# Attention and routed experts on one core: where the last batch's eight row sends stand in GpSimd's order

## The chip, the cores and the metric

The kernel runs on one core of a Trainium2 chip. The metric is the device time of one execution in microseconds, as the median over repeated executions. The core has five engines with a program order each: TensorE (PE, with its weight loads as PEld), VectorE (DVE), ScalarE (ACT), GpSimd (POOL) and SyncE (SP). They meet only at semaphores. DMAs are issued here by SP, ACT and POOL and run beside the engines.

## The reference

Four batches of 512 rows of 256 numbers pass a cross-attention with a residual, and then a feed-forward layer of eight experts, of which each row uses its best two.

```python
def reference(x, ctx_768, Wq, bq, Wk, bk, Wv, bv, Wr, W1, b1, W2, b2):
    n = layernorm(x)
    q, k, v = n @ Wq + bq, ctx_768 @ Wk + bk, ctx_768 @ Wv + bv
    x = x + softmax(q @ k.T / sqrt(256)) @ v          # per batch, 512 x 512 scores
    n = layernorm(x)
    top_v, top_i = top_k(softmax(n @ Wr.T), 2)        # two of eight experts for a row
    top_v = top_v / sum(top_v)
    for e in range(8):
        w_e = sum(where(top_i == e, top_v, 0))
        h = gelu(n @ W1[e].T + b1[e])                 # 256 -> 1024
        x = x + (h @ W2[e].T + b2[e]) * w_e           # 1024 -> 256
    return x
```

## The kernel before

**Two stages.** The first stage does attention and routing, batch after batch, and prepares the expert weights. The second works through 24 expert tiles. A tile is a block of rows that all go to one expert: 128 rows (one half) or 256 rows (two halves, a pair).

**How rows get to their expert.** `rows` is a buffer in device memory with a region for each expert. For every batch, POOL sends the normalised rows there with indirect DMAs (`send_rows`, the DMA is L523): four DMAs of 128 rows for each row's first expert (k = 0) and four for its second (k = 1), so eight sends for a batch. Each adds 16 to the semaphore `sent[b % 2]`. The sends of batch 3, the last, wait for `gate_ready`, which DVE sets with the row places of that batch (L1329).

**The tiles in order.** Tiles 0 and 1 are halves that hold rows of batches 0 and 1 (`MINI` = 2). Tiles 2 to 5 are pairs with rows of batches 0 to 2. From tile 6 on (`FIRST_LATE` = 6) the tiles are late ones: eleven pairs and seven halves, which may hold rows of any batch, the last included.

**What one tile does.** SP loads its rows (`load_rows`: a transposing DMA into `xT`, L429, and a small DMA into `xm`, L431). PE multiplies by the first weights (`hidden`, L799, 48 matmuls for a tile), ACT applies gelu (L1036), DVE splits the result into a high and a low half-precision part (`split`, L1686 and L1688), PE multiplies by the second weights (`second`, L817, 24 matmuls for each half), DVE scales and gates each half (`result`, L1709 and L1713, which sets `y_ready`), and POOL adds the half to the output with an indirect DMA (`scatter`, the DMA is L555, counted by the semaphore `added`). PE runs `hidden` of tile t+1 ahead of `second` of tile t.

**What SP waits for before a load.** `load_rows(t)` waits until `hidden(t-2)` has read the buffer of `xT` (L423), and, for t of 4 and more, until the scatters of the tiles up to t-4 have landed (L426), since they read `xm`. Ahead of the loads of the late tiles SP waits for the table of late tiles and for all sends of all batches (L451 to 453):

```python
            sp.wait_ge(tables_ready, 3)
            for i in range(2):
                sp.wait_ge(sent[i], 16 * QT * 4)
            for t in range(FIRST_LATE, NTILES):
                load_rows(t)
```

The first load after this is that of tile 6.

**What DVE does around it.** In its loop over tiles (from L1737) DVE begins turn t with the last half of tile t-1, then splits tile t+1, then does the first half of tile t. At the end of turn 3 it also works out the table of late tiles (`late_rows`, L1474 to L1489, which sets `tables_ready` to 3). So the second half of tile 3 follows `late_rows`.

**What POOL does around it.** Its order is written out by hand: the scatter of tile 0, the eight sends of batch 3, then the scatters of tiles 1 to 23. The first half of a tile waits for `added` too, so that its predecessors have landed; a second half waits for its `y_ready` alone.

Of the kernel before, what the change touches and what calls it, by code (L numbers as in the profile page):

```python
# [29 lines left out]
B, LQ, D = 4, 512, 256  # L30
# [5 lines left out]
QT = LQ // P  # L36
# [22 lines left out]
MINI = -(-((B - 2) * LQ - FIRST_E * (P - 1)) // P)  # L59
# [6 lines left out]
FIRST_LATE = MINI + EARLY  # L66
# [19 lines left out]
def is_pair(t):  # L86
    return TILES[t] < EARLY + PAIRS


def halves(t):  # L90
    return 2 if is_pair(t) else 1
# [48 lines left out]
def build(nc, x, ctxT, WqT, bq, WkT, WvB, WrT, W1T, b1, W2T, b2, rows, out):  # L140
    uses = projection_order()
    with ExitStack() as ctx:
# [318 lines left out]
        @block.gpsimd  # L461
        def _(pool):
            nc.gpsimd.memset(busy[:], 1.0).then_inc(busy_set, 1)
            nc.gpsimd.memset(ident[:], 0.0).then_inc(prep, 1)
            nc.gpsimd.memset(ones[:], 1.0).then_inc(prep, 1)
            nc.gpsimd.memset(send[0][:], 0.0).then_inc(prep, 1)
            nc.gpsimd.memset(ones32[:], 1.0)
            nc.gpsimd.memset(half[:], -0.5)
            nc.gpsimd.memset(euler[:], math.e)
            nc.gpsimd.memset(none[:], 0.0)  # L470
            nc.gpsimd.memset(again[:], 0.0)
            nc.gpsimd.memset(sq[:], 0.0)
            nc.gpsimd.memset(warm[:], 0.0)
            nc.gpsimd.memset(slot_min[:, PAIRS:LATE], float(PAIRS))
            nc.gpsimd.memset(slot_wide[:, 0:PAIRS], float(TR))
            nc.gpsimd.memset(slot_wide[:, PAIRS:LATE], float(P))

            exact = dict(allow_small_or_imprecise_dtypes=True)
            nc.gpsimd.iota(spare[:], pattern=[[P, 2]], base=N, channel_multiplier=1).then_inc(prep, 1)
            pool.wait_ge(prep, 4)  # L480
            nc.gpsimd.tensor_copy(send[0][:, 0:2, ROW - 1:ROW].bitcast(I32),
                                  spare[:].unsqueeze(2)).then_inc(prep, 1)
            nc.gpsimd.affine_select(out=ident[:], in_=ident[:], compare_op=ALU.not_equal, fill=1.0, base=0,
                                    pattern=[[-1, P]], channel_multiplier=1)

            nc.gpsimd.affine_select(out=before[:], in_=ones[:], compare_op=ALU.is_gt, fill=0.0, base=0,
                                    pattern=[[1, P]], channel_multiplier=-1)
            nc.gpsimd.iota(rank8[:], pattern=[[0, QT], [-1, E]], base=E, channel_multiplier=0, **exact)
            nc.gpsimd.iota(token[:], pattern=[[P, NT]], base=0, channel_multiplier=1)
            nc.gpsimd.iota(slot_no[:], pattern=[[1, EARLY]], base=0, channel_multiplier=0, **exact)  # L490
            nc.gpsimd.iota(slot_row[:], pattern=[[TR, EARLY]], base=0, channel_multiplier=0, **exact)
            nc.gpsimd.iota(slot_min[:, 0:PAIRS], pattern=[[1, PAIRS]], base=0, channel_multiplier=0, **exact)
            nc.gpsimd.iota(slot_add[:], pattern=[[1, LATE]], base=0, channel_multiplier=0, **exact)
            nc.gpsimd.iota(expert_no[:], pattern=[[1, E]], base=0, channel_multiplier=0, **exact)
            nc.gpsimd.iota(seg_no[:], pattern=[[1, SEG]], base=0, channel_multiplier=0, **exact)
            nc.gpsimd.iota(lane[:], pattern=[[P, 2]], base=0, channel_multiplier=1, **exact)
            nc.gpsimd.iota(base[:], pattern=[[REGION, E]], base=TR, channel_multiplier=0, **exact).then_inc(consts, 1)

            pool.wait_ge(consts, 1)

            roots = [0]

            def rsqrt(which, b, var, done):

                pool.wait_ge(var, b + 1)
                roots[0] += 1
                nc.gpsimd.tensor_scalar(vare[:, which, b * QT:(b + 1) * QT], mv[:, which, b * QT:(b + 1) * QT, 1],  # L507
                                        EPS, None, ALU.add).then_inc(eps_added, 1)
                pool.wait_ge(eps_added, roots[0])
                nc.gpsimd.tensor_tensor(rstd[:, which, b * QT:(b + 1) * QT], vare[:, which, b * QT:(b + 1) * QT],  # L510
                                        half[:, b * QT:(b + 1) * QT], ALU.pow).then_inc(done, 1)

            def second_over_first(b):

                pool.wait_ge(gap_ready, b + 1)
                nc.gpsimd.tensor_tensor(ratio[:], euler[:], gap[:], ALU.pow).then_inc(ratio_ready, 1)

            def send_rows(b, k, tiles=range(QT)):

                pool.wait_ge(gate_ready, b + 1)  # L520
                pool.wait_ge(row_split, 2 * (b + 1))
                for q in tiles:
                    pool.indirect_dma_start(out=rows, out_offset=bass.IndirectOffsetOnAxis(ap=place[:, b, k, q:q + 1], axis=0),  # L523
                                            in_=send[b % 2][:, q, :], in_offset=None).then_inc(sent[b % 2], 16)


            rsqrt(0, 0, ln_var, ln_rstd)
            for b in range(B):
                last = b == B - 1
                if not last:  # L530
                    rsqrt(0, b + 1, ln_var, ln_rstd)
                if not b:
                    pool.wait_ge(prep, 5)
                    for e in range(E):
                        pool.dma_start(rows[e * REGION:e * REGION + TR, :].rearrange("(h p) d -> p h d", p=P),
                                       send[0][:, 0:2, :]).then_inc(pads_set, 16)
                    pool.dma_start(out[N:N + TR, :].rearrange("(h p) d -> p h d", p=P),
                                   send[0][:, 0:2, 0:D]).then_inc(spare_set, 16)
                if b:
                    second_over_first(b - 1)  # L540
                    send_rows(b - 1, 0)
                if not last:
                    rsqrt(1, b, ln2_var, ln2_rstd)
                if b:
                    send_rows(b - 1, 1)
            rsqrt(1, B - 1, ln2_var, ln2_rstd)

            def scatter(t):

                for r in range(halves(t)):  # L550
                    pool.wait_ge(y_ready, BEFORE[t] + r + 1)
                    if r == 0:

                        pool.wait_ge(added, 16 * (BEFORE[t] + r))
                    pool.indirect_dma_start(out=out, out_offset=bass.IndirectOffsetOnAxis(  # L555
                                                ap=xm[:, t % MB, r, META - 1:META].bitcast(I32), axis=0),
                                            in_=y2[:, t % 2, r, :], in_offset=None, compute_op=ALU.add).then_inc(added, 16)


            second_over_first(B - 1)  # L560
            pool.wait_ge(stored, 16 * (B - 1))
            pool.wait_ge(spare_set, 16)
            scatter(0)
            send_rows(B - 1, 0)
            send_rows(B - 1, 1)
            for t in range(1, FIRST_LATE):
                scatter(t)

            pool.wait_ge(stored, 16 * B)
            for t in range(FIRST_LATE, NTILES):  # L570
                scatter(t)

        @block.tensor
        def _(pe):
# [1230 lines left out]
```

## Time and profile before

| | |
|---|---|
| median of 3 runs | 363.17 us (363.09 to 364.07) |
| the profiled execution | 362.01 us |
| its span, first to last instruction | 360.3 us |
| PE busy | 333.1 us, 92% of the span |
| DVE, ACT, POOL busy | 256.9, 188.7, 125.6 us |
| mean granted TensorE clock | 0.983 of full speed |

The span is what the trace shows. The 1.71 us around it are not in the trace. A matmul's busy time overlaps that of its neighbours, so the pace of PE is read from starts, not from the busy share. "Idle before" names what ended an engine's wait.

### The profile page before, as it was taken

The numbers are of one execution on the slowest core, as the hardware profiler recorded it, in microseconds if no ns is written. First come the engines' busy times: TensorE is split into PE (matmuls) and PEld (weight loads), VectorE is DVE, ScalarE is ACT, GpSimd is POOL, SyncE is SP. The second block draws the span as 40 slices with busy tenths as digits, with TensorE's granted clock in tenths as the row PEclk, the third lists the DMA queues.
The fourth block names the chain that finished last, engine by engine and source line by source line (L and its number), as shares of the span: only waits on it lengthen the run. The fifth ranks groups of instructions, "written<-read, shape, count | busy, mean of one in ns | idle before, by whom it ended". The sixth has DMA issues, their size and how long they took to land.

```text
span 360.3 us, 8736 instructions
## 1 busy us (share of the span) xinstructions
PE 333.1 (92%) x2658; PEld 269.3 (75%) x2659; DVE 256.9 (71%) x712; ACT 188.7 (52%) x333; POOL 125.6 (35%) x132
## 2 busy tenths in 40 slices
PE   8999988989988995999999999999999999999970
PEld 4556756646666674788788888889888898989860
DVE  3259578867969878989898766567676675767650
ACT  2489768877896885073244443335334344535400
POOL 6017114174155183047433333331313224231322
PEclk9999999999999999899999999999999999999995
DMA  7997955374567442833544643233423342343212
GB/s 233 371 317 239 318 163 176 109 240 132 204 215 222 124 136 59 163 60 108 70 64 61 61 61 46 46 49 50 54 46 52 51 65 36 56 51 57 31 16 29
DMA packets 51112, 41.82 MB, mean 116 GB/s; under 512 B 28541, under 2 KB 46526, under 8 KB 50942
## 3 DMA queue, kind: packets, MB, share of 16 engines
q1 hardware_dynamic: 40798, 27.36, 28.0%
q0 software_dynamic: 7872, 11.77, 18.2%
q10 hardware_dynamic: 2400, 2.13, 1.9%
q8 instruction: 26, 0.43, 0.5%
q14 instruction: 16, 0.13, 0.1%
HBM read 22.28 MB, written 13.86 MB: 100 GB/s over the span
## 4 chain that ended last, share of the span: by engine, by line
PE 66%; POOL 13%; issue 12%; DVE 3%; DMA 2%; ACT 1%; POOLq 1%; SPq 0%; DVEq 0%; ACTq 0%
PE o_ps L817 24%; PE s_ps L799 12%; PE t_ps L799 11%; POOL rows L523 8%; PE o_ps L663 4%; PE proj L631 4%; PE s_ps L644 3%; POOL rstd L510 2%; PE o_ps L577 2%; POOL vare L507 1%; PE t_ps L654 1%; PE proj L610 1%; DMA out<-y,xm 1%; PE proj L618 1%; PE proj L678 1%
## 5 line engine op out<-in xcount | busy, mean ns | idle before, releaser
L555 POOL DMA_INDIRECT out<-y,xm x39 | 61.6, 1579 | 123.8 <-DVE y L1713 112.6
L817 PE MATMUL o_ps<-w2h,gh 128*128 x312 | 85.6, 274 | 2.7 <-DVE gl L1688 2.6
L817 PE MATMUL o_ps<-w2h,gl 128*128 x312 | 85.6, 274 | 0.0
L817 PE MATMUL o_ps<-w2l,gh 128*128 x312 | 85.6, 274 | 0.0
L1036 ACT ACTIVATE g<-s_ps,b_sb,down 128x256 f32<-128x256 f32 (+1 forms) x100 | 45.4, 520 | 74.3 <-PE s_ps L799 72.5
L1686 DVE TENSOR_SCALAR gh<-g,up 128x512 f16<-128x512 f32 x78 | 38.5, 494 | 34.7 <-ACT g L1036 33.5
L1036 ACT ACTIVATE g<-t_ps,b_sb,down 128x256 f32<-128x256 f32 (+1 forms) x92 | 42.3, 528 | 37.9 <-PE t_ps L799 37.9
L1688 DVE SCALAR_TENSOR_TENSOR gl<-g,up,gh 128x512 f16<-128x512 f32 x78 | 58.7, 752 | 2.8
L799 PE MATMUL s_ps<-xT,w1h 128*128 128x256 f16 (+1 forms) x400 | 51.1, 252 | 0.7 <-DMA xT<-rows 0.7
L799 PE MATMUL t_ps<-xT,w1h 128*128 128x256 f16 (+1 forms) x368 | 48.5, 254 | 0.8 <-issue 0.8
L523 POOL DMA_INDIRECT rows<-send,place x32 | 34.1, 1065 | 33.6 <-DVE place L1329 25.3
L799 PEld LDWEIGHTS s_ps<-xT,w1h 128*128 x400 | 34.1, 98 | 5.4 <-issue 1.2
L817 PEld LDWEIGHTS o_ps<-w2h,gh 128*128 128x128 f16 x312 | 30.7, 98 | 7.6 <-issue 3.1
L799 PEld LDWEIGHTS t_ps<-xT,w1h 128*128 x368 | 32.1, 98 | 4.9 <-issue 1.0
L799 PE MATMUL s_ps<-xT,w1l 128*128 128x256 f16 (+1 forms) x200 | 34.1, 251 | 0.0
L817 PEld LDWEIGHTS o_ps<-w2l,gh 128*128 128x128 f16 x312 | 30.7, 98 | 3.8
L817 PEld LDWEIGHTS o_ps<-w2h,gl 128*128 128x128 f16 x312 | 30.7, 98 | 3.6
L799 PE MATMUL t_ps<-xT,w1l 128*128 128x256 f16 (+1 forms) x184 | 31.7, 254 | 0.0
L663 PE MATMUL o_ps<-v_sb,probsT 128*128 128x256 f32 x128 | 30.3, 383 | 0.0
L1709 DVE SCALAR_TENSOR_TENSOR y<-o_ps,undo,b_sb 128x256 f32<-128x256 f32 x39 | 18.9, 484 | 14.9 <-PE o_ps L817 9.5
L663 PEld LDWEIGHTS o_ps<-v_sb,probsT 128*128 128x128 f32 x128 | 23.4, 190 | 3.2 <-issue 0.5
L1218 DVE SCALAR_TENSOR_TENSOR w1l<-staged,up,w1h 128x1024 f16<-128x1024 f32 x14 | 17.6, 1276 | 4.4 <-ACT w1h L906 4.4
(230 smaller groups left out, 492.2 us busy)
## 6 DMA issues: line engine op xcount, KB each, us to landing
staged<-W2T SPq DMA_DIRECT2D x8, 1024.0 KB, 5.9
staged<-W1T SPq DMA_DIRECT2D x7, 1024.0 KB, 6.4
rows<-send POOLq DMA_DIRECT2D x8, 260.0 KB, 4.2
x_own<-x SPq DMA_DIRECT2D x2, 512.0 KB, 4.9
w2l<-W1T SPq DMA_DIRECT2D x1, 1024.0 KB, 10.8
out<-x_own ACTq DMA_DIRECT2D x2, 512.0 KB, 4.1
b_sb<-b SPq DMA_DIRECT2D x1, 1024.0 KB, 4.9
out<-y,xm POOLq DMA_INDIRECT x39, 3.9
```

The source lines that it names most:

```text
L523: pool.indirect_dma_start(out=rows, out_offset=bass.IndirectOffsetOnAxis(ap=place[:, b, k, q:q + 1], axis=0), in_=send[b % 2][:, q, :], in ...
L555: pool.indirect_dma_start(out=out, out_offset=bass.IndirectOffsetOnAxis(ap=xm[:, t % MB, r, META - 1:META].bitcast(I32), axis=0), in_=y2[: ...
L631: i = nc.tensor.matmul(bank[0:PART[c], 0:LQ], a_sb[:, t, c * P:c * P + PART[c]], normT[:, t, :], start=(t == 0), stop=(t == DC - 1))
L644: i = nc.tensor.matmul(s_ps[n % 2][:, 0:LK], qT[0:PART[c], c, q * P:(q + 1) * P], ctx_sb[b % 2][0:PART[c], c, :], start=(c == 0), stop=(c ...
L663: i = nc.tensor.matmul(o_ps[n % 2][:, 0:D], probsT[:, n % 2, k, :], v_sb[:, k, :], start=(k == 0), stop=(k == KT - 1))
L799: i = nc.tensor.matmul(h_ps[group % 4][:, to:to + width(t)], w[:, bass.ds(e, 1), at:at + P].rearrange("p a n -> p (a n)"), xT[:, t % XB, x ...
L817: i = nc.tensor.matmul(y_ps[n % 2][:, 0:D], l[:, t % 2, m, r * P:(r + 1) * P], w[:, bass.ds(e, 1), m * D:(m + 1) * D].rearrange("p a n -> ...
L1036: i = nc.scalar.activation(g[:, m, 0:width(t)], h_ps[group % 4][:, at:at + width(t)], ACT.Gelu, bias=b1_sb[:, bass.ds(e, 1), m:m + 1].rear ...
L1218: i = nc.vector.scalar_tensor_tensor(out=lo[:, n], in0=stages[STAGE[u]][:, n], scalar=up[:, u, 0:1].bitcast(F32), in1=hi[:, n], op0=ALU.mu ...
L1686: nc.vector.tensor_scalar(gh[:, t % 2, m, n], g[:, m, n], by, None, ALU.mult).then_inc(g_high, 1)
L1688: nc.vector.scalar_tensor_tensor(out=gl[:, t % 2, m, n], in0=g[:, m, n], scalar=by, in1=gh[:, t % 2, m, n], op0=ALU.mult, op1=ALU.subtract ...
L1709: nc.vector.scalar_tensor_tensor(out=y1[:, r, :], in0=y_ps[(BEFORE[t] + r) % 2][:, 0:D], scalar=undo[:, bass.ds(e, 1)], in1=b2_sb[:, bass. ...
```

## The change

The eight sends of batch 3 no longer stand in one row between the scatters of tile 0 and tile 1. Two stand behind tile 0's scatter, two behind tile 1's, and one behind each half of tiles 2 and 3. `send_rows` and `scatter` are given the DMAs and the halves that they issue; the waits in them are as before. Nothing changes on the other engines: PE, DVE, ACT and SP have the same instructions with the same waits in the same order.

```diff
-            scatter(0)
-            send_rows(B - 1, 0)
-            send_rows(B - 1, 1)
-            for t in range(1, FIRST_LATE):
-                scatter(t)
+            scatter(0, range(1))
+            send_rows(B - 1, 0, range(0, 2))
+            scatter(1, range(1))
+            send_rows(B - 1, 0, range(2, QT))
+            scatter(MINI, range(0, 1))
+            send_rows(B - 1, 1, range(0, 1))
...
+            scatter(MINI + 1, range(1, 2))
+            send_rows(B - 1, 1, range(3, QT))
+            for t in range(MINI + 2, FIRST_LATE):
+                scatter(t, range(halves(t)))
```

On POOL, from the last batch's `ratio` on (`rows<-send,place` is a send, `out<-y,xm` a scatter, x is the count), this stood in the kernel before:

```order
L516 TENSOR_TENSOR ratio<-euler,gap 128x4 [waits gap_ready]
L555 DMA out<-y,xm 2304x256 [waits y_ready,added,spare_set,stored]
L523 DMA rows<-send,place 18432x260 [waits row_split,gate_ready]
L523 DMA rows<-send,place 18432x260 x3
L523 DMA rows<-send,place 18432x260 [waits row_split,gate_ready]
L523 DMA rows<-send,place 18432x260 x3
L555 DMA out<-y,xm 2304x256 [waits added,y_ready] x2
```

All eight sends stood ahead of tile 1's scatter, which is the first of the last two. On POOL at the same place there stands now, up to the first half of tile 2:

```order
L516 TENSOR_TENSOR ratio<-euler,gap 128x4 [waits gap_ready]
L555 DMA out<-y,xm 2304x256 [waits y_ready,added,spare_set,stored]
L523 DMA rows<-send,place 18432x260 [waits row_split,gate_ready]
L523 DMA rows<-send,place 18432x260
L555 DMA out<-y,xm 2304x256 [waits added,y_ready]
L523 DMA rows<-send,place 18432x260 [waits row_split,gate_ready]
L523 DMA rows<-send,place 18432x260
L555 DMA out<-y,xm 2304x256 [waits added,y_ready]
```

Tile 1's scatter has moved ahead of six sends. On POOL a little later, from the second half of tile 2 to the first half of tile 4, there stands now:

```order
L555 DMA out<-y,xm 2304x256 [waits y_ready]
L523 DMA rows<-send,place 18432x260 [waits row_split,gate_ready]
L555 DMA out<-y,xm 2304x256 [waits added,y_ready]
L523 DMA rows<-send,place 18432x260 [waits row_split,gate_ready]
L555 DMA out<-y,xm 2304x256 [waits y_ready]
L523 DMA rows<-send,place 18432x260 [waits row_split,gate_ready]
L555 DMA out<-y,xm 2304x256 [waits added,y_ready]
```

The last send, the eighth, has moved behind the scatter of the second half of tile 3. On SP the load of tile 6 has these waits, in both kernels (`sent1` counts the sends of batches 1 and 3):

```order
L428 TENSOR_LOAD row_of [waits h_full,sent1,added,sent0,tables_ready]
L428 ISA x2
L429 ISA
L429 DMA_TRANSPOSE xT<-rows 128x4x256
L431 ISA
L431 DMA xm<-rows 128x2x4
```

Nothing moved here: the load waited for all eight sends before and does so now.

## Rows read from the trace of the kernel before

**Rows 1.** The page: shares by engine of the chain that ended last.
```profile
PE 66%; POOL 13%; issue 12%; DVE 3%; DMA 2%; ACT 1%; POOLq 1%; SPq 0%; DVEq 0%; ACTq 0%
```
**Rows 2.** That chain in order of time: start us, us, what.
```profile
1.39 5.87 PE o_ps L577 x14
...
170.47 3.78 DMA out<-y,xm
...
175.01 3.15 DMA xT<-rows
...
178.28 2.94 PE s_ps L799 x24
...
183.84 5.24 PE o_ps L817 x48
189.08 2.67 PE s_ps L799 x24
```
**Rows 3.** POOL in order of time: start us, us, operation, idle before and releaser.
```profile
160.23 1.01 POOL L523 DMA_INDIRECT rows<-send,place  x1 [4.71 <-DVE place L1329]
161.54 1.02 POOL L523 DMA_INDIRECT rows<-send,place  x1 [0.30 <-issue]
...
169.20 0.96 POOL L523 DMA_INDIRECT rows<-send,place  x1 [0.30 <-issue]
...
184.83 1.55 POOL L555 DMA_INDIRECT out<-y,xm  x1 [0.38 <-DVE y L1713]
```
**Rows 4.** PE in order of time, columns as for POOL.
```profile
144.07 0.37 PE L817 MATMUL o_ps<-w2h,gh 128*128 x1 [2.56 <-DVE gl L1688]
...
147.99 1.85 PE L678 MATMUL proj<-wr_sb,normT 128*128 128x8 f32 x16
149.91 1.24 PE L709 MATMUL s_ps<-busy 128*128 128x512 bf16 x5
...
177.28 0.27 PE L817 MATMUL o_ps<-w2h,gl 128*128 x1
```
**Rows 5.** SP's own waits: waited for, us in total, times, longest.
```profile
SPq L428 <- DVE row_of L1489: 1.8, 1, 1.8
```
**Rows 6.** SP in order of time: the load of tile 6.
```profile
184.65 1.26 SPq L429 DMA_TRANSPOSE xT<-rows  x1
```
**Rows 7.** DVE in order of time, columns as for POOL.
```profile
161.38 0.35 DVE L1713 TENSOR_SCALAR y<-y,gates 128x256 f32<-128x256 f32 x1
...
180.01 0.35 DVE L1713 TENSOR_SCALAR y<-y,gates 128x256 f32<-128x256 f32 x1
180.28 0.17 DVE L1474 COPY seg_end<-nextrow 128x16 f32<-128x16 f32 x1
...
184.20 0.35 DVE L1713 TENSOR_SCALAR y<-y,gates 128x256 f32<-128x256 f32 x1
184.98 0.48 DVE L1686 TENSOR_SCALAR gh<-g,up 128x512 f16<-128x512 f32 x1 [0.43 <-issue]
185.50 0.75 DVE L1688 SCALAR_TENSOR_TENSOR gl<-g,up,gh 128x512 f16<-128x512 f32 x1
```
**Rows 8.** The eight sends of batch 3 by line (ns, min/median/max), and their landing.
```profile
L523 POOL DMA_INDIRECT rows<-send,place x8: 959/963/1025, 160.2 to 169.2; - x8
...
DMA to landing us min/median/max: 2.4/2.5/3.4
```
**Rows 9.** The 24 transposing loads (line L429): landing.
```profile
DMA to landing us min/median/max: 2.5/3.2/4.7
```
**Rows 10.** Stretches: us; PE, PEld, DVE, ACT, POOL busy (count); PEclk; DMA; GB/s.
```profile
141.50:143.00 1.50, 0.01 (x1) 0.00 (x0) 1.50 (x3) 0.70 (x2) 0.00 (x0) 1.00 0.00 0
143.00:143.50 0.50, 0.00 (x0) 0.00 (x0) 0.46 (x2) 0.00 (x0) 0.00 (x0) 0.86 0.00 0
...
144.00:146.50 2.50, 2.43 (x12) 1.79 (x13) 2.46 (x4) 0.00 (x0) 0.00 (x0) 0.50 0.89 338
```
**Rows 11.** All scatters by line (ns, min/median/max).
```profile
L555 POOL DMA_INDIRECT out<-y,xm x39: 1548/1550/1807, 153.9 to 352.2; - x39
```

More of the change, by code:

```diff
@@ L516, in second_over_first, with send_rows @@
                 nc.gpsimd.tensor_tensor(ratio[:], euler[:], gap[:], ALU.pow).then_inc(ratio_ready, 1)
-            def send_rows(b, k, tiles=range(QT)):
+            def send_rows(b, k, tiles):
                 pool.wait_ge(gate_ready, b + 1)
@@ L540, in _ @@
                     second_over_first(b - 1)
-                    send_rows(b - 1, 0)
+                    send_rows(b - 1, 0, range(QT))
                 if not last:
@@ L544, in _, with scatter @@
                 if b:
-                    send_rows(b - 1, 1)
+                    send_rows(b - 1, 1, range(QT))
             rsqrt(1, B - 1, ln2_var, ln2_rstd)
-            def scatter(t):
-                for r in range(halves(t)):
+            def scatter(t, rows_of):
+                for r in rows_of:
                     pool.wait_ge(y_ready, BEFORE[t] + r + 1)
@@ L562, in _ @@
             pool.wait_ge(spare_set, 16)
-            scatter(0)
-            send_rows(B - 1, 0)
-            send_rows(B - 1, 1)
-            for t in range(1, FIRST_LATE):
-                scatter(t)
+            scatter(0, range(1))
[4 more added lines that the diff above has]
+            send_rows(B - 1, 1, range(0, 1))
+            scatter(MINI, range(1, 2))
+            send_rows(B - 1, 1, range(1, 2))
+            scatter(MINI + 1, range(0, 1))
+            send_rows(B - 1, 1, range(2, 3))
+            scatter(MINI + 1, range(1, 2))
+            send_rows(B - 1, 1, range(3, QT))
+            for t in range(MINI + 2, FIRST_LATE):
+                scatter(t, range(halves(t)))
             pool.wait_ge(stored, 16 * B)
             for t in range(FIRST_LATE, NTILES):
-                scatter(t)
+                scatter(t, range(halves(t)))
         @block.tensor
```

## The prediction

> **What bounds the kernel now.** I read the page's chain first, then that chain in order of time, then the engines in order of time around it. PE holds 66% of the chain, POOL 13% and "issue" 12% [rows 1]. In order of time, from tile 5 on the chain is PE alone, back to back to the last tile. Ahead of that it leaves PE once: it runs through the eight sends on POOL, the landing of tile 1's scatter, the load of tile 5 and so into PE at 178.28 [rows 2, 3]. So whatever delays a start of `hidden` in the second stage by some time delays the end by the same time, since PE has no slack behind it to win it back; and the sends stand at the very place where the chain enters PE.
>
> The stall in that place is small. The last matmul ahead of it starts at 177.28 [rows 4]. The 48 matmuls of two halves take 5.24 us [rows 2], which is 0.11 us from start to start, so PE was free at 177.39. It began `hidden(5)` at 178.28, because the rows of tile 5 landed at 175.01 + 3.15 = 178.16 [rows 2]. That is 0.89 us lost. The load started so late because it waits for tile 1's scatter, which started at 170.47 and landed at 174.25 [rows 2], behind eight sends that POOL issued from 160.23 on, 1.28 us apart [rows 3].
>
> The next load, that of tile 6, is the one that waits for all eight sends. In this trace the sends are no matter there: the last was issued at 169.20 and landed some 2.5 us later [rows 3, 8], and SP's wait ended with DVE's `row_of` [rows 5], so that the load started at 184.65 [rows 6]. With the median landing of 3.2 us [rows 9] its rows were there at 187.85, and PE took them at 189.08 without a stall [rows 2].
>
> **The change part by part.** It adds and removes no work. POOL still issues eight sends and the same scatters; the sends' waits for `gate_ready` and `row_split` were fulfilled at the first of them and cost nothing later.
>
> *What goes: tile 1's wait.* Tile 1's second result is there at 161.38 + 0.35 = 161.73 [rows 7]. With two sends ahead in place of eight, its scatter starts when the second has been issued: 161.54 + 1.02 + the gap of 0.30 = 162.86 [rows 3]. That is 170.47 - 162.86 = 7.6 us sooner, and the load of tile 5 lands that much sooner, long before 177.39. The stall of 0.89 us goes, and `hidden(5)` starts at 177.39.
>
> *What comes: the eighth send's wait.* The eighth send now stands behind the scatter of the second half of tile 3. POOL issues that scatter at 184.83, as soon as DVE's result at 184.20 is finished [rows 3, 7]. This result doesn't move: DVE works without a pause from the first half of tile 3 (180.01) through the table of late tiles (from 180.28) to it [rows 7], and neither waits for POOL here. The seventh send does no harm: it follows the first half of tile 3, whose result is ready at 180.36 [rows 7], so with the same 0.28 us to POOL's start, 1.55 for the scatter, 0.30 and 0.96 it is out by 183.45, before 184.83. Then, step by step:
> - the scatter of 184.83 holds POOL 1.55 us [rows 3]: 186.38
> - the gap between two issues, 0.30 [rows 3]: the eighth send starts at 186.68
> - it lands 2.5 us later [rows 8]: 189.18
> - SP needs from a landing to the start of a transposing load what it needed for tile 5, 175.01 - 174.25 = 0.76 [rows 2]: 189.94
> - the load of tile 6 lands after 3.15, as tile 5's did [rows 2]: 193.09
> - PE starts 0.13 later, as in 178.28 against 178.15 (the load's start and its 3.15 give 178.16, rounded) [rows 2]: `hidden(6)` at 193.22.
>
> PE is ready for `hidden(6)` at 177.39 + 2 x 5.24 = 187.87 (48 matmuls of `hidden(5)` and 48 of `second(4)`, all 256 columns wide, by the 5.24 us of rows 2). It stands idle for 5.35 us, in order, with `second(5)` queued behind `hidden(6)`; ACT and DVE have nothing of tile 6 to do meanwhile and finish tile 5. Against before, `hidden(6)` starts 193.22 - 189.08 = 4.14 us later. The 0.89 us won ahead of it are inside this difference: PE only arrives sooner at the new wait.
>
> *What the idle time does to the clock.* The trace has one long idle time of PE near the second stage. PE had done its last work at 141.5; the granted clock was 1.00 until 143, 0.86 on average in the half microsecond behind that, and 0.50 (the lower level, 1.2 GHz) from 144.0 to 146.5, although PE was busy again from 144.07 on [rows 4, 10]. The 24 matmuls of that start took 147.99 - 144.07 = 3.92 us in place of 5.24 / 2 = 2.62 [rows 2, 4], so the clock cost 1.30 us. An idle time of 5.35 us is twice that one, so I expect the clock to fall again. The bounds: nothing, if it doesn't fall, and about 2.4 us, from the program's first 14 matmuls of 512 columns, which took 5.87 us [rows 2] where five later ones took 1.24 [rows 4], so 14 would take 3.5. I take 1.30, the nearest row, with an idle time in the middle of work.
>
> *Sum.* 4.14 + 1.30 = 5.44 us. The profiled execution took 362.01 (span 360.3 and 1.71 around it), so by its own time the changed kernel takes 367.45. The median of the runs is 1.16 us above that execution; on it the sum gives 363.17 + 5.44 = 368.6.
>
> The other terms' bounds: the send's landing was 2.4 to 3.4 [rows 8], so -0.1 to +0.9; the load's landing 2.5 to 4.7 [rows 9], so -0.65 to +1.55. With the clock's 0 to 2.4 all low ends give 4.14 - 0.75 = 3.4 us (366.6), all high ends 4.14 + 0.9 + 1.55 + 2.4 = 9.0 us (372.2).
>
> One thing could stretch the issue itself. Two halves of `split` ran on DVE under the scatter of 184.83 (184.98 and 185.50), and this scatter took 1.55 us, as the median of all 39 did [rows 3, 7, 11]; so DVE's work of this kind costs POOL's issue nothing that the rows show. The Trainium skill says otherwise in "SBUF — State Buffer", section "Who interferes with whom": VectorE in a two-port mode holds the port pair that it shares with GpSimd for a whole instruction, and GpSimd, which must write the DMA's descriptors through it, is fully blocked. By that rule the eighth send, which also falls under a `split`, could wait out one of its instructions, 0.75 us at most [rows 7], and the sum would be 6.2 us.
>
> **The rivals.**
> - *The stall without the fall of the clock.* For it: at 177.39 to 178.28 PE idled too and went on at full pace. Against it: that was a sixth of the idle time expected here. Price 4.14 us: 367.3.
> - *Not slower: the sends still come in time, and the removed stall is the whole effect.* Place: the load of tile 6. For `hidden(6)` to start at 187.87, the eighth send must have landed by 187.87 - 0.13 - 3.15 - 0.76 = 183.83; up to 185.04 it would be even with before. For it: the sends landed 13 us before their need in the old order [rows 3, 6, 8]. Against it: the scatter ahead of the send isn't even issued by then, as its result ends at 184.55. Were that result taken before the table of late tiles, 3.9 us sooner (184.20 against 180.28 [rows 7]), the send would land at 185.26, still too late for any gain. Price -0.89 us: 362.3, which is within 0.3%.
> - *The issue is held up, too.* POOL's eighth send waits out an instruction of `split` that DVE has under way, 0.75 us at most [rows 7]: 5.44 + 0.75 = 6.2 us, 369.4. Against it stands the scatter of 1.55 us under the same work.
> - *The load and the send land slowly together.* The send shares a queue with the scatter issued 1.85 us ahead of it, and the load follows at once. With 3.4 and 4.7 us the sum is 5.44 + 2.45 = 7.9 us: 371.1. For it: such values are in the rows. Against it: 4.7 is the largest of 24.
>
> That the change doesn't do what it says is excluded by the order of POOL's instructions.
>
> **How the numbers follow.** The forecast has 0.76, the stall at full clock 0.07, the case without a loss 0.07, the held issue 0.04, the slow landings 0.06. The time is that of the forecast, 368.6. The range goes from 366.6, the sum of the low ends, to 370.6, the forecast with 2.0 us more, which takes in either the clock's upper end (369.7) or both a slower send and the held issue. It leaves out the slow landings, the case without a loss and a little of the forecast's own spread. About 0.3%, 1.1 us, is what a measurement of this kernel can tell from no change. Every case but one is slower by more than that: 0.93. Of the 0.07 without a loss, 0.05 are within 0.3%, and 0.02 are left for a gain beyond it that I have no mechanism for.
>
> **What would show it.** Right: `hidden(5)` follows the matmul ahead of it without a wait; tile 1's scatter starts near 162.9; the eighth send starts near 186.7; SP's wait ahead of the load of tile 6 ends with a send and not with `row_of`; PE has an idle time of about 5.3 us ahead of `hidden(6)`, ended by the load; the granted clock is 0.50 for a few microseconds around that start. Wrong: if the load of tile 6 starts near 184.65, the step of the eighth send falls; if PE idles but the matmuls behind go at full pace, the clock's term falls; if PE loses time in other places of the second stage, the claim that nothing else moves does.

## The result and the profile after

The changed kernel takes 369.43 us (median of 8 runs, 368.05 to 369.71) against 363.16 us (8 runs, 362.16 to 364.07). The ratio is 1.0164, 95% interval 1.0145 to 1.0183: slower by about 6 us. The forecast was 368.6 us in a range of 366.6 to 370.6. The profiled execution took 367.59 us with a span of 365.9 us, 5.6 us above the span before.

| | before | after |
|---|---|---|
| span | 360.3 | 365.9 |
| PE busy | 333.1 (92%) | 333.9 (91%) |
| share of the chain: PE, DMA | 66%, 2% | 60%, 5% |
| start of `hidden(5)` | 178.28 | 177.28 |
| start of `hidden(6)` | 189.08 | 193.12 |

All line numbers of PE, DVE and ACT are 9 higher in the changed kernel; POOL's and SP's are the same. POOL in order of time, after (start us, us, operation, idle before and releaser), to be held against [rows 3]:

```profile
159.86 1.01 POOL L523 DMA_INDIRECT rows<-send,place  x1 [4.82 <-DVE place L1338]
161.18 1.02 POOL L523 DMA_INDIRECT rows<-send,place  x1 [0.30 <-issue]
162.50 1.59 POOL L555 DMA_INDIRECT out<-y,xm  x1 [0.30 <-issue]
...
182.31 0.99 POOL L523 DMA_INDIRECT rows<-send,place  x1 [0.30 <-issue]
184.62 1.56 POOL L555 DMA_INDIRECT out<-y,xm  x1 [1.32 <-DVE y L1722]
186.49 0.98 POOL L523 DMA_INDIRECT rows<-send,place  x1 [0.30 <-issue]
```

Tile 1's scatter is issued at 162.50 in place of 170.47. The last send of the batch is issued at 186.49 in place of 169.20, since POOL waited 1.32 us for DVE before the scatter ahead of it. SP's own waits after, from 170 to 200 us (waited for, us in total, times, longest), against [rows 5]:

```profile
SPq L423 <- DMA rows<-send,place: 18.6, 1, 18.6
```

SP now waits for a send, 18.6 us in one piece; its wait for DVE's `row_of` is gone. The chain in order of time, after (start us, us, what):

```profile
186.49 2.54 DMA rows<-send,place
...
189.83 3.15 DMA xT<-rows
192.98 0.14 issue
193.12 4.08 PE s_ps L808 x24
197.20 2.62 PE t_ps L808 x24
199.82 5.24 PE o_ps L826 x48
205.06 2.62 PE s_ps L808 x24
```

The chain enters PE at tile 6 now, no longer at tile 5 as in [rows 2]. PE in order of time at the two places, after:

```profile
177.17 0.27 PE L826 MATMUL o_ps<-w2h,gl 128*128 x1
177.28 0.60 PE L808 MATMUL s_ps<-xT,w1h 128*128 128x256 f16 x4
...
193.12 1.03 PE L808 MATMUL s_ps<-xT,w1h 128*128 128x256 f16 x4 [5.19 <-DMA xT<-rows]
```

`hidden(5)` follows the matmul ahead of it without a wait, and `hidden(6)` has waited 5.19 us. The stretches around it, after (us; busy time of PE, PEld, DVE, ACT, POOL with counts; PEclk; DMA; GB/s):

```profile
191.00:192.00 1.00, 0.00 (x0) 0.00 (x0) 0.93 (x4) 0.00 (x0) 0.24 (x1) 1.00 0.69 148
192.00:193.00 1.00, 0.00 (x0) 0.00 (x0) 0.27 (x1) 0.00 (x0) 1.00 (x1) 0.69 0.64 117
193.00:194.00 1.00, 0.88 (x5) 0.69 (x6) 0.00 (x0) 0.00 (x0) 0.70 (x2) 0.50 0.14 16
194.00:195.00 1.00, 1.00 (x6) 0.70 (x5) 0.00 (x0) 0.00 (x0) 1.00 (x1) 0.50 0.83 140
195.00:196.00 1.00, 1.00 (x8) 0.76 (x6) 0.00 (x0) 0.00 (x0) 0.19 (x1) 0.60 1.21 203
```

The granted clock (the column before the last two) fell while PE was idle. It was 0.50, 1.2 GHz, until 195 us and 0.60 on average in the microsecond behind that, so `hidden(6)` began at half pace. Its first 24 matmuls took 4.08 us; before they took 2.67 [rows 2].

The account: `hidden(6)` starts 193.12 - 189.08 = 4.04 us later, and its first part takes 4.08 - 2.67 = 1.41 us more. That is 5.45 of the 5.6 us by which the spans differ. Behind it PE waits for nothing to the end in both kernels, so nothing is won back.

### The profile page after: what moved, and what is told of

Same layout as the page of the kernel before. It is cut to its first block, busy times and chain, and to the rows that moved or that the text cites. A ratio compares the mean times of both kernels' runs of the same rounds, so it can differ in the third digit from the quotient of the medians.

```text
span 365.9 us, 8740 instructions
## 1 busy us (share of the span) xinstructions
PE 333.9 (91%) x2658; PEld 270.1 (74%) x2659; DVE 257.1 (70%) x712; ACT 188.7 (52%) x333; POOL 124.9 (34%) x132
## 4 chain that ended last, share of the span: by engine, by line
PE 60%; issue 14%; POOL 13%; DMA 5%; DVE 3%; ACT 1%; SPq 1%; POOLq 1%; DVEq 0%; ACTq 0%
PE o_ps L826 23%; PE s_ps L808 11%; PE t_ps L808 10%; POOL rows L523 7%; PE o_ps L672 4%; PE proj L640 4%; PE s_ps L653 3%; DMA out<-y,xm 2%; POOL rstd L510 2%; POOL out L555 2%; DMA w1l<-WvB 1%; POOL vare L507 1%; PE proj L619 1%; PE t_ps L663 1%; PE proj L627 1%
## 5 line engine op out<-in xcount | busy, mean ns | idle before, releaser
L555 POOL DMA_INDIRECT out<-y,xm x39 | 60.7, 1556 | 130.5 <-DVE y L1722 127.0
L808 PE MATMUL s_ps<-xT,w1h 128*128 128x256 f16 (+1 forms) x400 | 51.9, 255 | 5.2 <-DMA xT<-rows 5.2
```

Of the source, the lines that this page charges most:

```text
L808: i = nc.tensor.matmul(h_ps[group % 4][:, to:to + width(t)], w[:, bass.ds(e, 1), at:at + P].rearrange("p a n -> p (a n)"), xT[:, t % XB, x ...
```

## The experiments

The kernel before ran again beside every group; its medians there were 363.26 (22 runs), 363.17 (11) and 362.99 (15). The theory: the landing of the eighth send sets the load of tile 6, the end moves with the start of `hidden(6)`, and the clock adds its own term. The rival: it is the taking of turns between sends and scatters that costs.

### The eighth send one scatter sooner (pair_tile3)

```diff
             scatter(MINI + 1, range(0, 1))
-            send_rows(B - 1, 1, range(2, 3))
+            send_rows(B - 1, 1, range(2, 4))
             scatter(MINI + 1, range(1, 2))
-            send_rows(B - 1, 1, range(3, QT))
```

> The changed kernel with one step undone: the eighth send stands with the seventh behind the first half of tile 3, ahead of the scatter of its second half. Theory (the landing of the eighth send sets the load of tile 6, and the end moves with it): the eighth send starts near 183.6 us instead of 186.49, lands near 186.1, the load of tile 6 starts near 186.9 and hidden(6) near 190.2, 1.1 us later than in the kernel before and 2.9 us earlier than in the changed one; PE is idle 2.4 us there, and the clock costs 0 to 1.5 us. Median 364.3 to 365.8. Rival (it is the spreading itself that costs: single issues between scatters, with longer landings): one place fewer of seven, so about as slow as the changed kernel, 368.5 to 369.5.

Measured: 365.84 us (8 runs), ratio 1.0072, interval 1.0051 to 1.0092, which is 2.6 us above the kernel before. The chain in order of time:

```profile
183.81 2.58 DMA rows<-send,place
...
187.21 3.78 DMA xT<-rows
190.99 0.14 issue
191.12 2.81 PE s_ps L807 x24
```

The send moved 2.68 us ahead and the median 3.6 us, so the theory holds and the rival falls, by which five places for the sends in place of six (not seven, as the expectation has it) would change little. By the spans of the two profiles it is 3.1 us: `hidden(6)` starts 2.00 us sooner, and what comes behind its start is 1.1 us shorter. The number was missed a little, 365.84 against an upper end of 365.8: the load landed in 3.78 us, not in 3.15, and `hidden(6)` started at 191.12, not at 190.2. In this profile PE idled 2.91 us ahead of it and the clock didn't fall there (2.81 us for the 24 matmuls).

### Four places, but the last three sends behind tile 2 (three_tile2)

```diff
             scatter(MINI, range(1, 2))
-            send_rows(B - 1, 1, range(1, 2))
-            scatter(MINI + 1, range(0, 1))
-            send_rows(B - 1, 1, range(2, 3))
-            scatter(MINI + 1, range(1, 2))
-            send_rows(B - 1, 1, range(3, QT))
-            for t in range(MINI + 2, FIRST_LATE):
+            send_rows(B - 1, 1, range(1, 4))
+            for t in range(MINI + 1, FIRST_LATE):
```

> The last three sends stand together behind the second half of tile 2; the sends are still in four places. Theory: the eighth send starts near 177.6 and lands near 180.1, before the table of late tiles is done, so the load of tile 6 is set by row_of again, near 184.4; tile 1's scatter is as early as in the changed kernel, so hidden(5) starts without a stall and hidden(6) 0.9 to 1.2 us earlier than in the kernel before. Median 362.0 to 362.6, 0.6 to 1.2 us below the kernel before. Rival (spreading costs): between the two kernels, some 366.

Measured: 361.71 us (7 runs), ratio 0.9962, interval 0.9940 to 0.9983. It is faster than the kernel before, by about 1.4 us, and a little below the 362.0 to 362.6 that were expected. SP's own waits from 170 to 200 us:

```profile
SPq L428 <- DVE row_of L1494: 3.3, 1, 3.3
```

The load of tile 6 hangs on DVE's table again, as in [rows 5]. Taking turns in four places costs nothing that can be seen: the rival falls.

### Only tile 1's scatter moved (six_tile1)

```diff
             scatter(1, range(0, 1))
-            send_rows(B - 1, 0, range(2, QT))
-            scatter(MINI, range(0, 1))
-            send_rows(B - 1, 1, range(0, 1))
...
-            for t in range(MINI + 2, FIRST_LATE):
+            send_rows(B - 1, 0, range(2, 4))
+            send_rows(B - 1, 1, range(0, 4))
+            for t in range(MINI, FIRST_LATE):
```

> Only the scatter of tile 1 is moved: it stands behind two sends, and the other six sends stand in a row behind it. Theory: as with the last three behind tile 2, the stall of 0.89 us ahead of hidden(5) goes and nothing comes in its place: 362.0 to 362.6. The scatters of tile 2 start up to 3 us later than in the changed kernel, which nobody waits for. Rival (spreading costs in proportion to the places): two places, so between 363 and 365. A second rival (the removed stall gives nothing, because hidden(6) waits for row_of and its load anyway): 363.2, hidden(6) at 189.1.

Measured: 361.83 us (12 runs), ratio 0.9966, interval 0.9950 to 0.9981, and the same as with three sends behind tile 2. This too is a little below what was expected. POOL in order of time:

```profile
171.10 1.06 POOL L523 DMA_INDIRECT rows<-send,place  x1 [0.30 <-issue]
172.47 1.72 POOL L555 DMA_INDIRECT out<-y,xm  x1 [0.30 <-issue]
174.49 1.85 POOL L555 DMA_INDIRECT out<-y,xm  x1 [0.30 <-issue]
```

The scatters of tile 2 came late, behind the sends, and nobody waited for them. The chain in order of time is PE from before 160 us on:

```profile
172.49 5.24 PE o_ps L819 x48
177.73 2.62 PE s_ps L801 x24
...
188.21 2.62 PE s_ps L801 x24
```

`hidden(5)` starts where `second(3)` ends (172.49 + 5.24 = 177.73) and `hidden(6)` at 188.21, 0.87 us sooner than before. Counted from the end of `second(3)`, it is 1.21 us sooner (10.48 us in place of 189.08 - 177.39 = 11.69): the stall of 0.89 us, and 0.32 us by which the 24 matmuls behind that stall were slow (2.94 [rows 2] in place of 2.62). So moving tile 1's scatter ahead is worth some 1.2 us in the profile, as long as the eighth send is early; the interval of the runs, 0.7 to 1.8 us, can't tell that from 0.89. Both orders beat both kernels.

### The old order, but the eighth send late (last_alone)

```diff
+            scatter(0, range(0, 1))
+            send_rows(B - 1, 0, range(0, 4))
+            send_rows(B - 1, 1, range(0, 3))
+            scatter(1, range(0, 1))
...
+            scatter(MINI + 1, range(0, 2))
+            send_rows(B - 1, 1, range(3, 4))
```

> The order of the kernel before, seven of the eight sends in a row ahead of tile 1's scatter, but the eighth send alone behind the scatter of the second half of tile 3, where the changed kernel has it. Theory (the eighth send's place is the whole loss): it starts near 186.5 us, hidden(6) near 193.1, and the median is that of the changed kernel, 368.8 to 369.8. The stall ahead of hidden(5) is gone or below 0.1 us too, as one send fewer stands ahead of tile 1's scatter. Rival (the loss comes from sends and scatters taking turns): one turn in place of six, so no more than 364.5.

Measured: 369.35 us (4 runs), ratio 1.0158, interval 1.0128 to 1.0188: the whole loss of the change, from one send alone. The chain in order of time, in an execution that was some 1.5 us late already when the second stage began:

```profile
186.32 1.54 POOL out L555
...
188.16 2.57 DMA rows<-send,place
...
191.55 3.35 DMA xT<-rows
...
195.04 5.30 PE s_ps L804 x24
200.34 2.75 PE t_ps L804 x24
```

The send follows the scatter, the load the send, PE the load; ahead of `hidden(5)` PE has no wait here either. The clock's term is larger here than in the changed kernel's profile: 5.30 + 2.75 - 2 x 2.62 = 2.81 us.

### The eighth send one scatter later (last_tile4)

```diff
             scatter(MINI + 1, range(1, 2))
+            scatter(MINI + 2, range(0, 1))
             send_rows(B - 1, 1, range(3, QT))
-            for t in range(MINI + 2, FIRST_LATE):
+            scatter(MINI + 2, range(1, 2))
+            for t in range(MINI + 3, FIRST_LATE):
```

> The changed kernel with the eighth send one scatter later: behind the first half of tile 4. Theory: that scatter starts at 191.76, the send near 193.6, 7.1 us later than in the changed kernel; hidden(6) near 200.2, PE idle 12.4 us ahead of it, and the median rises by as much, to 376.0 to 377.5, since PE makes up nothing later. Rival (some of the late load is made up by slack further on): below 375.

Measured: 376.19 us (4 runs, 376.11 to 376.48), ratio 1.0363, interval 1.0336 to 1.0389. The chain in order of time:

```profile
193.36 2.47 DMA rows<-send,place
...
196.64 3.63 DMA xT<-rows
...
200.41 5.30 PE s_ps L810 x24
205.71 2.64 PE t_ps L810 x24
```

The send is 6.87 us later than in the changed kernel, `hidden(6)` 7.29 us, the median 6.8 us. Lateness of this send goes through to the end, and nothing of it is made up. (The two profiles lie 8.5 us apart, the 7.29 us and 1.2 us more behind the start of `hidden(6)`, where the clock stayed low for longer.)

### DVE's second result of tile 3 ahead of the table (result_first)

```diff
-                if t:
+                if t and t != MINI + 2:
                     result(t - 1, halves(t - 1) - 1, before)
...
                 if t == MINI + 1:
+                    result(t, halves(t) - 1, now)
                     late_rows()
```

> The changed kernel with DVE's second result of tile 3 taken ahead of the table of late tiles. Theory: the scatter ahead of the eighth send then waits for POOL itself and no longer for DVE: it starts near 183.6 instead of 184.62, the eighth send near 185.5, hidden(6) near 192.1, and the median falls by 1.0 us to 368.0 to 368.9; the table is done 0.9 us later, near 184.4, which nobody waits for. Rival (the send's time doesn't hang on DVE's order): no change, 369.4.

Measured: 367.74 us (4 runs, 367.32 to 369.47), ratio 1.0123, interval 1.0096 to 1.0150. POOL in order of time:

```profile
184.24 0.98 POOL L523 DMA_INDIRECT rows<-send,place  x1 [0.30 <-issue]
185.53 1.75 POOL L555 DMA_INDIRECT out<-y,xm  x1 [0.31 <-issue]
187.58 1.26 POOL L523 DMA_INDIRECT rows<-send,place  x1 [0.30 <-issue]
```

The scatter ahead of the eighth send follows the seventh send by the bare gap of 0.31 us; the wait for DVE, 1.32 us in the changed kernel, is gone. The whole second stage came some 2 us late in this profile, the slowest of the four executions; counted from the batch's first send (161.90 here, 159.86 in the changed kernel), the eighth send is 0.95 us sooner. The median is 1.7 us lower where 0.5 to 1.4 were expected; the intervals of this run and of the changed kernel overlap, so by time it is a hint, by the rows it is shown.

### PE kept busy ahead of hidden(6) (after_warm, after_warm5, after_warm24)

```diff
                     if t + 1 == FIRST_LATE:
                         pe.wait_ge(tables_ready, 3)
+                        pe.wait_ge(g_ready, GROUPS[FIRST_LATE] - 3)
+                        keep_warm(20, h_ps[GROUPS[FIRST_LATE] % 4])
```

`after_warm5` is the same kernel as `after_warm`, `after_warm24` has 24 for 20.

> The changed kernel with 20 matmuls of 512 columns on ones put ahead of hidden(6) on PE, which keep it busy for 4.3 of the 5.2 us in which it would be idle; their result is overwritten. Theory (4.1 us of the loss are the late load, the rest is the clock): hidden(6) starts at the same time, near 193.1, the granted clock stays 1.00, its first 24 matmuls take 2.6 us instead of 4.08, and the median falls by 1.3 to 2.2 us to 367.2 to 368.1. Rival (the part of the loss above 4.1 us lies elsewhere in the second stage, as in slower scatters): median stays near 369.4.

> The changed kernel with the 20 matmuls ahead of hidden(6) again, with more rounds, since the first time left the time between 367.0 and 371.7. Theory: the fall of the clock is a term of its own, so the median is 1.3 to 2.2 us below the changed kernel: 367.2 to 368.1. Rival (the clock's term is real in the profile but is given back or falls elsewhere): 369 or more.

> The changed kernel with 24 instead of 20 matmuls of 512 columns ahead of hidden(6), so that they cover nearly all of its 5.2 us of idle time (24 x 0.216 = 5.2 us). With 20, a rest of 1.5 to 2.2 us stayed idle, and the clock fell in one profile and not in the other. Theory (what the loss has above 4.1 us is the clock): the clock no longer falls there, hidden(6) still starts at the same time, and the median is 366.3 to 367.6, where the two runs with the highest clock were. Rival (the matmuls themselves or the load cost it back): 369 or more.

Measured: 368.94 us (4 runs, 367.00 to 371.66), 369.68 us (6 runs, 366.33 to 370.14) and 368.30 us (6 runs, 367.44 to 369.42). The intervals of their ratios, 1.0126 to 1.0220, 1.0113 to 1.0188 and 1.0120 to 1.0183, all hold the changed kernel's 1.0164. None gained what was expected in the median, and the second met the number of its rival, 369 or more. The chain of the second, where the clock fell all the same, in order of time:

```profile
186.78 3.94 DMA rows<-send,place
...
191.54 3.16 DMA xT<-rows
...
194.83 4.23 PE s_ps L808 x24
199.06 2.87 PE t_ps L808 x24
```

And of the third:

```profile
186.51 3.83 DMA rows<-send,place
...
191.16 3.47 DMA xT<-rows
...
194.76 2.81 PE s_ps L808 x24
197.57 2.62 PE t_ps L808 x24
```

With 24 matmuls the clock stayed at its upper level in this profile (2.81 and 2.62 us). But the send landed after 3.83 and 3.94 us in these two profiles, where it took 2.47 to 2.73 us in the other six with a late or half-late eighth send, the first of these three included (2.63). In the third, what the clock gave, the landing took back: `hidden(6)` started at 194.76 in place of 193.12. Whether the added matmuls slow that landing, or two profiles happened to have slow ones, isn't settled; the first two are the same kernel, so the 20 matmuls alone don't bring it about. In the six runs of the second, two with a mean clock of 0.989 took 366.33 and 367.08 us and four with 0.975 to 0.982 took 369.39 to 370.14, so runs of one kernel lay some 3 us apart along with their clock. But this mean covers the whole run, and in the kernel before 0.987 went with 362.75 to 365.05 us; what a fall of the clock at `hidden(6)` costs has to be read from the profiles.

### PE kept busy near 144 us, in the better order (six_warm)

```diff
                 if t == 1:
+                    pe.wait_ge(x2_ready, NT)
+                    keep_warm(11, y_ps[BEFORE[1] % 2])
                     for m in range(MC):
                         second(t, now, 0, m)
```

> The order with only tile 1's scatter moved (six sends in a row behind it), and 11 matmuls of 512 columns on ones ahead of second(1), in the 2.56 us in which PE idles near 144 us in every profile here, the kernel before included. It tests the row from which the clock's term was taken. Theory: the clock no longer falls near 144, the 24 matmuls of second(1) take 2.6 us instead of 3.9, and the median falls by 0.8 to 1.5 us against 361.83. Rival (the split results are late anyway and the clock's time there is hidden behind DVE): 361.8.

Measured: 361.26 us (10 runs), ratio 0.9962, interval 0.9937 to 0.9988: 0.6 us below the order without the 11 matmuls where 0.8 to 1.5 were expected, not apart by the intervals. PE's clock was 1.00 through this place, and yet most of the gain was lost further on. PE in order of time at tile 6:

```profile
187.88 0.62 PE L801 MATMUL s_ps<-xT,w1h 128*128 128x256 f16 x4 [0.86 <-DMA xT<-rows]
```

PE came 1.2 us sooner than without the 11 matmuls (187.02 in place of 188.21) and waited 0.86 us for the load of tile 6, which still hung on DVE's table (the chain goes from `row_of` at 183.70 to the load at 184.50). It is the change's own mistake in small: what is won ahead of a wait that another engine sets is lost at it.

## Why the prediction was right, and where it was off

- **The removed stall** went as forecast: `hidden(5)` without a wait. The step behind it was off: tile 1's scatter was not only issued sooner, it also landed more slowly (5.2 us in place of 3.8), and the load of tile 5 started at 168.48, 6.5 us sooner and not 7.6. That load had time to spare, so it cost nothing. The stall itself was worth more than the 0.89 us of the prediction: the clock stayed up behind it, as the prediction says, but the first 24 matmuls took 2.94 us [rows 2] in place of 2.62.
- **The eighth send's step** held in each link: the scatter ahead at 184.62 (184.83 forecast), the send at 186.49 (186.68), its landing in 2.54 (2.5), the load at 189.83 (189.94) in 3.15 (3.15), `hidden(6)` at 193.12 (193.22), PE's idle time 5.19 us (5.35). One send alone brings the whole loss, and one scatter more or less ahead of it moves the time with it. That the links met to about 0.2 us is partly luck: the load took the same 3.15 us as that of tile 5, where the profiles of the other orders with a late or half-late eighth send have 3.16 to 3.78.
- **DVE's place in it**: the result that holds the scatter ahead of the send stands behind the table of late tiles, and taken ahead of it the wait on POOL goes.
- **The clock's term**: the clock fell as forecast, and that cost 1.41 us in the changed kernel's profile against the 1.30 of [rows 4]; but its upper bound of 2.4 was too low. In the profiles of the three other kernels with a stall of over 4 us and no added matmuls it cost 1.81 (`result_first`), 2.70 (`last_tile4`) and 2.81 us (`last_alone`). Some 0.19 us of each belong to the restart and not to the clock, since 24 matmuls take 2.81 us in place of 2.62 behind a wait with the clock up too (`pair_tile3`, `after_warm24`). That the fall is a term of its own shows behind the start of `hidden(6)`: from there to the end of the span the seven profiles whose clock stayed up there take 171.2 to 171.7 us (171.22 in the kernel before), and the five whose clock was low 172.8 to 174.2 (172.78 in the changed kernel).
- **The median** lies 0.8 us above the forecast, while the profiled execution, 367.59, is only 0.14 us above the 367.45 that the sum gives for it. The prediction took the median to lie 1.16 us above the profiled execution, as it did before; it was 1.84 us, since the profiled execution, with a mean clock of 0.982, was the fastest of ten, of which the median takes eight. Six of the others had 0.974 to 0.978 and took 368.89 to 369.71 us. Where this time lies isn't shown. A longer fall of the clock at `hidden(6)` is one candidate. Falls in the first stage are another: in `last_alone`, `result_first` and `after_warm` the granted clock was 0.83 on average from 100 to 110 us, where the nine other profiles have 1.00, and the first send of batch 3 started at 161.12 to 161.90 us, in the others at 159.61 to 160.80.
- **DVE's `split` under the issue**: the send of 186.49 took 0.98 us, where the eight sends of before took 0.96 to 1.03 [rows 8], with an instruction of `split` on DVE from 186.49 to 187.24. So the held issue didn't come about here; DVE's next instruction, at 187.16, took 0.54 us where its kind takes 0.48. But that DVE's work costs POOL's issue nothing, as the prediction reads its rows, was too strong. In the kernel before, the scatter at 175.00 started 0.09 us into a `tensor_scalar` of 0.48 us and took 1.81 us, where the median is 1.55 [rows 11]; the one at 185.07 in `pair_tile3` did the same and took 1.85 us. The eighth send of `result_first` took 1.26 us. So the price in these rows is some 0.3 us, not 0.75. The Trainium skill states in "SBUF — State Buffer", section "Who interferes with whom", that a VectorE instruction in a two-port mode and GpSimd can't use their shared ports at once, that the one that issues first has them for its whole instruction, and that `tensor_scalar` can enter such a mode. The two scatters agree with that: 0.39 us of the `tensor_scalar` were left when they started. The send of 186.49 doesn't test it, as the instruction under its start was a `scalar_tensor_tensor`, from which the prediction also took its 0.75 us.
- **The rivals**: the removed stall alone, with the eighth send in time, is a real effect of about -1.4 us, as two experiments showed (-0.9 us, as the prediction priced it, lies within both intervals); in the changed kernel it is swallowed. The slow landings didn't come in its profile.

## What to carry to other kernels

When a step is moved to clear a wait, look for every later wait that counts it, above all one that counts the whole group and so its last member. A stall is worth removing only if the next wait on that engine isn't set by something that doesn't move; here what was won at tile 5 paid where the eighth send was early, and was lost at tile 6 where it was late, even with one scatter fewer ahead of it (`pair_tile3`). And a stall of an engine with a granted clock can cost more than its length: the 4.0 us by which `hidden(6)` started later became 5.6 us in the profile and 6.3 us in the median.

## What the runs showed of the hardware

The cost of a PE stall isn't fixed by its length. In the four profiles with an idle time of 4.45 to 12.74 us ahead of `hidden(6)` and no added matmuls the granted clock stayed at its lower level behind the restart, for a time that differed from profile to profile, and the matmuls there took 1.4 to 2.8 us more. After 2.91 us of idle time (`pair_tile3`) it didn't fall there at all. One and the same kernel did both: in `after_warm` the clock stayed up through an idle time of 1.63 us and behind it, and in `after_warm5`, after 2.23 us, it fell behind the restart. PE was idle until 194.83 and busy from then on, and the clock went down near 196. The stretches there, with the columns as above:

```profile
195.00:196.00 1.00, 1.00 (x11) 0.90 (x11) 0.00 (x0) 0.00 (x0) 0.49 (x1) 1.00 0.74 113
196.00:197.00 1.00, 1.00 (x7) 0.72 (x6) 0.00 (x0) 0.27 (x1) 0.00 (x0) 0.51 0.98 102
197.00:198.00 1.00, 1.00 (x7) 0.69 (x6) 0.07 (x1) 0.76 (x2) 0.00 (x0) 0.50 1.24 225
198.00:199.00 1.00, 1.00 (x6) 0.76 (x5) 0.96 (x2) 0.00 (x0) 0.00 (x0) 0.50 0.49 47
```

PE was fully busy in each of these microseconds, and ran three of them at half its clock. Near 144 us, where PE idled for the same 2.56 us in three profiles, it went three ways: in the kernel before the clock fell while PE was idle [rows 10], in `six_tile1` it was 1.00 until 145 us, with PE busy again from 143.89 on, and 0.50 from 146 to 148, and in `after_warm` it stayed at 1.00 from 140 to 150 us.
